# Wider chunks of the modulation weights, and bfloat16 row broadcasts, in an adaLN block

**Profiler page.** One profiled execution on the slowest core, in us unless ns is written; L12 is line 12 of the kernel. 1 busy time (PEld: TensorE's weight loads), 2 busy tenths in 40 slices (PEclk: granted clock), 3 DMA queues, 4 the chain that ended last, 5 costly groups with the idle time before them and its releaser, 6 DMA issues.

```text
span 1327.7 us, 8136 instructions; the slowest of 8 cores (1306.2 to 1327.7 us)
## 1 busy us (share of the span) xinstructions
PE 649.6 (49%) x2520; PEld 281.2 (21%) x2520; DVE 357.1 (27%) x606; ACT 299.3 (23%) x450; POOL 68.5 (5%) x72
## 2 busy tenths in 40 slices
PE   0755756139869688970034321653134631435314
PEld 0111115114424333430011111211121211202112
DVE  0000000560040300002414344152532524434342
ACT  0000000033233242320441213302153022430232
POOL 0101100000000000000000000300002000200003
PEclk9978875569979789995555755766556765657657
DMA  8379650533020000007000000200002010020001
GB/s 164 120 181 220 173 161 1 95 64 64 1 32 0 1 0 0 0 23 199 0 1 0 32 0 0 95 0 32 0 0 95 0 32 0 1 95 32 0 0 64
DMA packets 32886, 65.74 MB, mean 50 GB/s; under 512 B 2501, under 2 KB 15174, under 8 KB 32846
## 3 DMA queue, kind: packets, MB, share of 16 engines
q0 software_dynamic: 17360, 44.04, 15.1%
q1 hardware_dynamic: 15486, 21.18, 4.8%
HBM read 75.70 MB, written 8.39 MB: 63 GB/s over the span
## 4 chain that ended last, share of the span: by engine, by line
PE 42%; DVE 20%; ACT 15%; DMA 14%; issue 7%; SPq 1%; DVEq 0%; ACTq 0%; POOLq 0%; POOL 0%; PEldq 0%
PE pb L67 42%; DMA wmq<-wmod 7%; DVE h L67 3%; DVE x_fma L67 3%; ACT o_bf L67 3%; ACT ouxq L67 2%; DVE ouxq L67 2%; DVE x_fmb L67 2%; DMA fwS<-ffn_w 2%; DVE x L67 2%; DVE xq_i L67 2%; DVE rowsB L67 2%; ACT h L67 2%; DMA bias_c<-ffn_b 2%; DMA x_fmb<-x_fm 2%
## 5 line engine op out<-in xcount | busy, mean ns | idle before, releaser
L67 PE MATMUL pb<-wmq,silc 128*1 128x384 f32 x256 | 104.7, 572 | 94.5 <-DMA wmq<-wmod 56.3
L67 PE MATMUL pb<-ouxq,fqT 128*128 128x512 bf16 x256 | 63.9, 416 | 73.7 <-ACT ouxq L67 73.7
L67 PE MATMUL pb<-ouxq,woT 128*128 128x512 bf16 x256 | 65.3, 423 | 7.1 <-DVE ouxq L67 7.1
L67 PEld LDWEIGHTS pb<-wmq,silc 128*1 128x1 f32 x256 | 23.2, 94 | 175.3 <-issue 175.3
L67 DVE COPY mrow<-pb 1x384 f32<-1x384 f32 x16 | 8.7, 545 | 189.4 <-PE pb L67 189.4
L67 PE MATMUL pb<-id_f,x_fmb 128*128 128x128 f32 x32 | 8.2, 437 | 93.5 <-DVE x_fmb L67 93.5
L67 ACT ACTIVATE ouxq<-x 128x4096 bf16<-128x4096 f32 x4 | 14.5, 3616 | 174.4 <-DVE x L67 174.4
L67 PE MATMUL pb<-ouxq,zc_b 128*1 128x512 bf16 x32 | 13.4, 596 | 80.4 <-ACT o_bf L67 80.4
L67 ACT ACT_TABLE_LOAD x16 | 20.5, 1283 | 141.1 <-POOL amx L67 44.3
L67 DVE TENSOR_REDUCE ws_c<-fwS 128x1 f32<-128x1024 f32 x8 | 9.1, 1213 | 157.2 <-DMA fwS<-ffn_w 157.2
L67 PE MATMUL pb<-id_b,wqb 128*128 128x128 bf16 x64 | 9.4, 300 | 85.6 <-ACT wqb L67 55.5
(11 more groups left out here) (126 smaller groups left out, 1065.9 us busy)
## 6 DMA issues: line engine op xcount, KB each, us to landing
wmq<-wmod POOLq DMA_DIRECT2D x16, 1536.0 KB, 10.9
x_fmb<-x_fm SPq DMA_DIRECT2D x8, 1024.0 KB, 5.3
out_fm<-h SPq DMA_DIRECT2D x4, 2048.0 KB, 7.4
x_tm<-x_tm POOLq DMA_DIRECT2D x4, 1024.0 KB, 11.6
x_fma<-x_fm POOLq DMA_DIRECT2D x4, 1024.0 KB, 9.2
fwS<-ffn_w SPq DMA_DIRECT2D x1, 4096.0 KB, 25.9
wqT<-wq_t POOLq DMA_DIRECT2D x1, 2048.0 KB, 28.6
wkT<-wk_t POOLq DMA_DIRECT2D x1, 2048.0 KB, 22.5
```

What stands on the lines that cost most here:

```text
L67: ins = f(*a, **kw)
```

**Timings so far.**

| what | value |
|---|---|
| time, median of 2 runs | 1332.26 us (1330.42 to 1334.09) |
| time of the profiled execution | 1329.32 us |
| its span, slowest core | 1327.7 us |
| spans of the eight cores | 1306.2 to 1327.7 us |
| PE busy | 649.6 us (49%) |
| DVE busy | 357.1 us (27%) |
| ACT busy | 299.3 us (23%) |
| chain that ended last | PE 42%, DVE 20%, ACT 15%, DMA 14%, issue 7% |
| mean granted clock of TensorE, slowest core | 0.708 |

**Computes.**

```python
mod = (_silu(L0_c) @ L0_wmod).reshape(L0_c.shape[0], 6, 1, -1)
sa, ca, ga, sb, cb, gb = (mod[:, 0], mod[:, 1], mod[:, 2], mod[:, 3], mod[:, 4], mod[:, 5])
ga = (2 * (ga >= 0) - 1) * jnp.maximum(jnp.abs(ga), 0.25)
gb = (2 * (gb >= 0) - 1) * jnp.maximum(jnp.abs(gb), 0.25)
h = _layernorm(x, axis=-1) * (1 + ca) + sa
x = x + ga * _L0_attn_ref(h, L0_attn_Wq, L0_attn_Wk, L0_attn_Wv, L0_attn_Wu, L0_attn_Wo)
h = _layernorm(x, axis=-1) * (1 + cb) + sb
x = x + gb * _L0_ffn_ref(h, L0_ffn_weight, L0_ffn_bias)
return x
```

**Patch.** Chunks of `wmod` have 512 columns (2 MB) instead of 384, so there are twelve; the weight loads between them follow after chunks 2, 5 and 8 instead of 2, 6 and 10. The table `sel8` and the rows `lrow` and `qrow` are bfloat16 instead of float32, on the host too; the statistics are computed in float32 as before and rounded when they are copied to these rows.

```diff
-    dsel = nc.dram_tensor("sel8", [8, 8 * 128], F32, kind="ExternalInput")
+    dsel = nc.dram_tensor("sel8", [8, 8 * 128], BF16, kind="ExternalInput")
...
-    sel8 = sb("sel8", [8, 8 * 128], F32)
+    sel8 = sb("sel8", [8, 8 * 128], BF16)
...
-    lrow = sb("lrow", [8, 128], F32)
+    lrow = sb("lrow", [8, 128], BF16)
...
-    qrow = sb("qrow", [8, 128], F32)
+    qrow = sb("qrow", [8, 128], BF16)
...
-    wmq = sb("wmq", [128, 2 * 3072], F32, at=U0 + 24576)
+    wmq = sb("wmq", [128, 2 * 4096], F32, at=U0 + 24576)
...
-    NW = 16
+    NW = 12
...
-        return ld(wmq[:, (i % 2) * 3072:(i % 2 + 1) * 3072],
-                  dap(dwm, i * 384, [[6 * D, 128], [128 * 6 * D, NC], [1, 384]]))
+        return ld(wmq[:, (i % 2) * 4096:(i % 2 + 1) * 4096],
+                  dap(dwm, i * 512, [[6 * D, 128], [128 * 6 * D, NC], [1, 512]]))
...
-                    ins = e.matmul(pb[7][0:1, 0:384], silc[:, dc:dc + 1],
-                                   wmq[:, (i % 2) * 3072 + dc * 384:
-                                       (i % 2) * 3072 + dc * 384 + 384],
+                    ins = e.matmul(pb[7][0:1, 0:512], silc[:, dc:dc + 1],
+                                   wmq[:, (i % 2) * 4096 + dc * 512:
+                                       (i % 2) * 4096 + dc * 512 + 512],
...
-                return e.tensor_copy(out=mrow[:, i * 384:(i + 1) * 384],
-                                     in_=pb[7][0:1, 0:384])
+                return e.tensor_copy(out=mrow[:, i * 512:(i + 1) * 512],
+                                     in_=pb[7][0:1, 0:512])
...
-        if i == 6:
+        if i == 5:
             sch.op("gpsimd", wfull(wvT, "wv_t"), inc=sWv, event="l_wv", inc_n=16)
-        if i == 10:
+        if i == 8:
             sch.op("gpsimd", wfull(wuT, "wu_t"), inc=sWu, event="l_wu", inc_n=16)
...
-            need = (seg + 127) // 384
+            need = (seg + 127) // 512
```

More of the change, by code:

```diff
@@ L1209, in _host_aux @@
                       np.ones(128, np.float32)) for r in range(8)],
-            axis=1),
+            axis=1).astype(bf),
         "sel33b": np.stack([(np.arange(33) == 0).astype(np.float32),
```

**Outcome.** The kernel now needs 3.1% less time.

| | before | after |
|---|---|---|
| time, median | 1331.16 us (8 runs) | 1288.9 us (9 runs, 1284.68 to 1291.86) |
| ratio to before, 95% interval | 1 | 0.9685 (0.9665 to 0.9705) |
| time of the profiled execution | 1329.32 us | 1305.62 us |
| span of the slowest core | 1327.7 us | 1303.5 us |
| spans of the eight cores | 1306.2 to 1327.7 us | 1271.5 to 1303.5 us |

The kernel became 42 us faster (3.15% of 1331.16 us). In the profiled execution of the kernel after, cores 0 and 1 took some 22 us more than the other six in stage A, which the timed runs do not show, so its span stands above the median time; the ratios leave such disturbed executions out, a median may include one, and what a variant saves is worked out from its ratio, on 1331.16 us.

The account below looks back on a forecast made before the run. The prediction took the first 200 us as bound by the `wmod` stream and the normalisations by their float32 broadcasts. It summed 1332.3 - 28.6 - 2 = 1301.7 us, forecasting 1302 us, 8 times in 10 between 1289 and 1315 us.

Parts of the forecast that it names:

- eleven times 2.6 us: Normalisation broadcasts in bfloat16: about 2.6 us saved per group, eleven of twelve groups counting, 28.6 us in all.
- I put this stage at 2 us saved: First 200 us, bound by the `wmod` stream: twelve loads instead of sixteen save 2 us, with 8 us either way.
- those now carry a third more: First matmuls wait for small tables landing behind the first large loads (22.90 us of waiting), which now carry a third more.
- The slower case: `wmod` stream: waits behind weights grow from 22.70 to about 34 us four times; about 1349 us; over 2% slower: 0.02.

**Why the prediction was right on the rows and wrong on the chunks.**

**The time.** I forecast 1302 us, between 1289 and 1315 us, as 28.6 us from the rows and 2 us from the chunks. The kernel took 1288.9 us, 42 us less than before. The direction held; the time lies on the lower bound of the range, and one term of the sum, the chunks, is the main reason. Measured one by one the rows save 30.7 us and the chunks 14.4 us, 45.1 us together, which within the intervals is the 42 us of both.

**The main cause: the bfloat16 broadcasts.** With the rows and their table alone in bfloat16 the kernel took 1301.3 us, 30.7 us of the 42 us. Eight float32 broadcasts took 3.76 us with the engines behind them standing still, eight bfloat16 ones 1.02 us. The step "eleven times 2.6 us" was right in kind and in number: twelve groups, and the one of the second tile hidden behind a load of `x_fma` that still takes 8.87 us. The size was a little low: I had put eight bfloat16 matmuls at 1.03 to 1.20 us; at 1.02 us a group gives back 2.74 us, and eleven give 30.1 us, which fits the measured 30.7 us (25.2 to 36.3 us by its interval). The last two groups of stage A are an exception on most cores: there the bfloat16 matmuls ran at a granted clock of 1.00 and took 0.60 us, but some of the float32 ones before were short of 3.76 us as well (2.0 to 2.6 us).

**The step that failed: "I put this stage at 2 us saved".** For the stream of `wmod` I had forecast 2 us, with 8 us either way. With the wider chunks alone the kernel took 1317.8 us, 14.4 us less (8.7 to 20.1 us), and the end of the first stage moved from 225.7 us to 214.7 us on the mean of the cores. I had compared bytes with bytes and found them equal, and counted four copies saved. What I left out stood in the chain before: four short waits of 7.5 to 8.8 us, each for a load that was asked for only when the queue was empty (DMA share 0.00 in the last 4 us before three of them). PE worked on the other buffer for part of each and then stood idle for 2.8 to 4.1 us. With two buffers, a load is asked for only when the matmuls and the copy of the chunk in its buffer are done. After each chunk that came late behind a weight tensor, the next chunk was there already, but the one after it was only asked for then, and PE ran into it. With chunks of 2 MB and three of them for each weight tensor, the long wait follows at once and three of the four short waits vanish; on core 1 of the whole change the waits on the chain fell from 93.8 to 74.3 us, and the longer groups of matmuls took 6.8 us of that back.

**What stands behind this.** A third buffer with sixteen chunks of the old width took away all short waits and gave 1279.2 us, 22 us less than with the rows alone (1301.3 us), with equal busy time of the DMA engines and 24 us less idle time. Moving two of the three weight loads to later chunks, with sixteen chunks and bfloat16 rows, left the time at 1301.5 us, so that other place brings nothing. Loading the wide chunks in runs of 1 KB left the complete change at 1289.25 us, so it is not the longer runs of the wide chunks. The wide chunks with the change complete also show 5 us less busy time (131.5 against 136.5 us) than before; with the chunks alone it is 1.6 us, and how much of the 14 us such a difference may give is open. Not tried were narrow chunks with a weight tensor after every third one, so how much of the 14 us is the number of chunks, and how much that only three follow each weight tensor, is not shown.

**The term against the change: "those now carry a third more".** I feared that the first matmuls, which wait for small tables behind the first large loads, would start later. They did not: on core 1 the tables were there at 32.4 us before and at 32.6 us after, though 1 MB more stood ahead of them in the first two loads, and the first matmul started at 34.8 and 34.5 us on the mean of the cores. With three chunks of 1.5 MB ahead of them it started at 36.7 us, so more loads ahead of the tables can cost something; the change just did not show it. The 2 us of the sum had this fear in it.

**The slower case.** It had the long waits grow from 22.70 to about 34 us, four times over, with chunks a third larger. There are three of them, one for each weight tensor between the chunks, and the longest measured 22.78 us. The weight tensor and the chunk ahead of it do not wait for the last buffer: they were asked for 5.3 us before the load that PE waits for in the kernel before (61.45 and 66.70 us) and 7.1 us before it after the change (67.52 and 74.61 us), so a longer group of matmuls covers more of that queue.

**What to carry to other kernels.**

A small matmul that only broadcasts or transposes scalars is worth looking for when the next pass waits for it: in bfloat16 a group of eight fell from 3.76 to 1.02 us, if the result may be rounded so. In a stream of loads with two buffers, do not compare bytes alone; list the waits of the chain one by one and ask for each when its buffer was freed. A short wait of one load's length says that the queue was dry, and a third buffer of the old width, one eighth more room than two wide ones, takes it away more surely (22 us here) than a wider chunk (14 us). A wait can cost more than its length: the matmuls behind a long one took 7.5 us instead of 5.3 us a group, at a granted clock that had fallen to 0.50.

**What the runs showed of the hardware that was not expected.**

- The number of packets did not follow the number of runs: 17360 packets for the sixteen chunks of 1536 B runs (16384 runs of `wmod`), 17808 for 2 KB (12288), 18000 for 1 KB (24576), 15824 for 3 KB (8192), and the busy time of the stage stayed between 131.5 and 139.0 us in all kernels.
- The small tables were in place at 32.4 and 32.6 us on core 1 whether 7.3 or 8.4 MB of reads had been asked for ahead of them (two chunks of `wmod` and the 4.2 MB of `wq_t`). With three narrow chunks, 8.9 MB, the first matmul came 2.3 us later than with two of them (36.7 against 34.4 us, means of the cores); with the wide chunks asked for in halves of 1 KB runs it came at 31.6 us.
- A group of sixteen float32 matmuls of 384 columns took 5.32 us at a granted clock of 1.00 and 6.9 to 7.8 us behind the three long waits (core 1, before), where the clock began at 0.50. Eight small bfloat16 broadcasts took 1.01 us at 0.50 and 0.60 us at 1.00.
- A layout of `wmod` in which each chunk lies in one piece shortened two of the waits behind a weight tensor from 18.60 and 18.33 us to 15.55 and 14.68 us, with less than 5 us of busy time saved; its effect on the time, ratio 0.9740 (0.9682 to 0.9797), is not told apart from that of the rows alone.
